# Softmax maxima of the first seven pairs moved into the stage of their sums, in a fused GNN and mixture-of-experts kernel

### What does this kernel compute?

```python
def gat(feat, dist, W, w_att_src, w_att_dst, src, dst):      # feat = layernorm(x)
    ft = (feat @ W).reshape(n, 4, 64)
    e_src, e_dst = (ft * w_att_src).sum(-1), (ft * w_att_dst).sum(-1)
    e = leaky_relu(e_src[src] + e_dst[dst], 0.2)
    ex = exp(e - segment_max(e, dst)[dst])
    a = ex / segment_sum(ex, dst)[dst] * dist
    return segment_sum(ft[src] * a, dst)                     # n x 256
x = x + gat(layernorm(x), ...)
x = x + ffn(layernorm(x))   # sum over 8 experts of gate * (relu(bn(relu(bn(x W1)) W2)) Wo + bo)
```

### What was edited?

The maxima of pairs 0, 1 and 2 are found tile by tile, each tile in a pass of its own (`passes`), in the stage of their sums; both passes run over all of the buffers, and only the tile named is loaded anew. For pairs 3 to 6 one pass for both tiles begins in step 0 of the stage of their sums and ends in step 1; for later pairs nothing is moved. The steps of the other work of pairs 0 to 2 are set anew. The last three parts of the diff are of the bodies of TensorE, ScalarE and VectorE. The gathers of pairs 1 to 3, which waited for events of other engines, now each follow a small iota on GpSimd that waits for the one before it (`rest`); those of pair 4 get that beside their waits.

```diff
+LATE = 7
+RESTED = 5
...
+    def __init__(self, sums, shift_dst, bounds, onehots, residuals, turn, products=None, passes=((None, (0, 1)),), low=True, rush=False):
+        self.sums, self.shift_dst, self.bounds, self.onehots = sums, shift_dst, bounds, onehots
+        self.residuals, self.turn, self.passes, self.low, self.rush = residuals, turn, passes, low, rush
+        self.products = products or {s - 1: chunks for s, chunks in sums.items()}
+
+    def begins(self, s):
+
+        return [(k, tiles) for k, (r, tiles) in enumerate(self.passes) if r is not None and r == s]
+
+    def ends(self, s):
+
+        return self.begins(s - 1)
...
-STEADY = Plan(0, dict(SOON), 1, 3, {3: (0,), 4: (1,), 5: (2,), 6: (3,)}, {5: (0,), 6: (1,)}, 7)
-PLANS = {0: Plan(0, dict(SOON), 1, 3, {3: (0,), 4: (1,), 5: (2,), 6: (3,)}, {5: (0,), 6: (1,)}, 6, low=False),
-         1: Plan(3, {5: (0,), 6: (1, 2, 3)}, 4, 5, {6: (0,), 7: (1, 2, 3)}, {7: (0, 1)}, 8, runs=2, low=False),
-         2: Plan(2, {4: (0, 1), 5: (2, 3)}, 3, 4, {5: (0, 1), 6: (2, 3)}, {5: (0,), 6: (1,)}, 7, runs=1, low=False)}
+USUAL = dict(sums=dict(SOON), shift_dst=1, bounds=3, onehots={3: (0,), 4: (1,), 5: (2,), 6: (3,)}, residuals={5: (0,), 6: (1,)}, turn=7)
+STEADY = Plan(**USUAL)
+PLANS = {0: Plan({2: (0,), 3: (1,), 5: (2,), 6: (3,)}, 5, 6, {5: (0, 1), 6: (2,), 7: (3,)}, {3: (0,), 7: (1,)}, 8,
+                 products={1: (0,), 2: (1,), 4: (2, 3)}, passes=((0, (0,)), (3, (1,))), low=False, rush=True),
+         1: Plan({2: (0,), 3: (1,), 5: (2,), 6: (3,)}, 5, 6, {6: (0, 1), 7: (2, 3)}, {5: (0,), 7: (1,)}, 8,
+                 products={1: (0,), 2: (1,), 4: (2,), 5: (3,)}, passes=((0, (0,)), (3, (1,))), low=False, rush=True),
+         2: Plan({2: (0,), 3: (1,), 4: (2,), 5: (3,)}, 4, 5, {5: (0, 1), 6: (2, 3)}, {4: (0,), 6: (1,)}, 7,
+                 products={1: (0,), 2: (1,), 3: (2,), 4: (3,)}, passes=((0, (0,)), (2, (1,))), low=False, rush=True)}
+for n in range(NATIVE, LATE):
+    PLANS[n] = Plan(**USUAL, passes=((0, (0, 1)),))
...
+def found(g, k):
+
+    return sum(len(plan_of(Pair(n)).passes) for n in range(g.n)) + k + 1
...
+            def rest(row):
+
+                if row:
+                    pool.wait_ge(rested, row)
+                pool.iota(beat[:], [[1, NT]], base=0, channel_multiplier=0).then_inc(rested, 1)
 
             def pace(g, row):
 
-                if g.n in early:
-                    event = early[g.n].get(row)
-                    if event is not None:
-                        pool.wait_ge(*event)
+                if 1 <= g.n < RESTED:
+                    rest((g.n - 1) * 2 * TE + row)
+                if g.n < 4:
                     return
                 f, step, kind, r = Pair(g.n - 3), FROM, 0, row
                 while r >= BEHIND[step % EX][kind]:
...
-                    if late(g) and s == plan.logits:
-                        turn_carry(g)
+                    for k, tiles in plan.ends(s):
+                        turn_carry(g, k)
...
-                    if late(g) and s == plan.runs:
-                        turn_runs(g)
                     if g is not None:
                         for c in plan.sums.get(s, ()):
                             aggregate(g, c)
+                    for k, tiles in plan.begins(s):
+                        turn_runs(g, k)
                     if a is not None and not late(a) and s == 6:
-                        turn_runs(a)
+                        turn_runs(a, 0)
                     if a is not None and not late(a) and s == 7:
-                        turn_carry(a)
+                        turn_carry(a, 0)
...
-                    if late(g) and s == plan.runs:
-                        keep_esrc(g)
-                    if late(g) and s == plan.logits:
-                        exp_logits(g)
+                    for k, tiles in plan.begins(s):
+                        keep_esrc(g, k, tiles)
+                    for k, tiles in plan.ends(s):
+                        exp_logits(g, k, tiles)
...
             def body(f, g, a):
                 plan = plan_of(g)
                 for s in range(EX + 1):
                     run = f is not None and s < EX
-                    if late(g) and s == 0:
+                    if late(g) and not g.begins(1) and s == 0:
                         edge_sum(g)
-                    if late(g) and s == plan.logits:
-                        carries(g)
-                    if g is not None and s == plan.logits:
-                        logits(g)
+                    for k, tiles in plan.ends(s):
+                        carries(g, k)
+                        logits(g, k)
+                    if g is not None and not late(g) and s == 0:
+                        logits(g, 0)
                     if run and s == 0:
                         gates(f)
                     if run and a is not None and s in (0, 2):
                         make_onehot_t(a, s // 2)
-                    if g is not None and not late(g) and s == plan.logits:
-                        weigh(g)
+                    if g is not None and not late(g) and s == 0:
+                        weigh(g, 0, (0, 1))
                     if run and s == 0:
                         gates_sum(f)
                     if g is not None and plan.low:
@@ -1513,8 +1510,8 @@
                             low_part(g, c)
                     if run and s == 2:
                         add_bias(f)
-                    if g is not None:
-                        for c in plan.messages(s):
+                    if g is not None and not plan.ends(s):
+                        for c in plan.products.get(s, ()):
                             messages(g, c)
                     if a is not None and s == plan.shift_dst:
                         shift_dst(a)
@@ -1522,9 +1519,9 @@
                         for u in plan.residuals.get(s, ()):
                             if u == 0:
                                 residual(g, u)
-                    if a is not None and late(g) and s == plan.bounds + 2:
+                    if plan.rush and s == plan.bounds + 2:
                         row_bounds(a)
-                    if a is not None and late(g):
+                    if plan.rush:
                         for u in plan.residuals.get(s, ()):
                             if u == 1:
                                 residual(g, u)
@@ -1535,28 +1532,27 @@
                         for c in plan.onehots.get(s, ()):
                             make_onehot(a, c)
                     if a is not None and not late(a) and s == 6:
-                        runs(a)
-                    if not late(g) and g is not None:
+                        runs(a, 0)
+                    if g is not None and not plan.rush:
                         for u in plan.residuals.get(s, ()):
                             if u == 1:
                                 residual(g, u)
-                        if f is None and s == max(plan.residuals):
-                            norm1(g, 0)
-                            norm1(g, 1)
                     if a is not None and not late(a) and s == 7:
                         edge_sum(a)
-                        carries(a)
+                        carries(a, 0)
                     if run and (s >= 2 or not f.begins(1)):
                         add_y(*before(f, s, 2))
-                    if f is not None and g is not None and not late(g) and s == max(plan.residuals):
+                    if g is not None and not plan.rush and s == max(plan.residuals):
                         norm1(g, 0)
                         norm1(g, 1)
-                    if a is not None and not late(g) and s == plan.bounds:
+                    if a is not None and not plan.rush and s == plan.bounds:
                         row_bounds(a)
-                    if late(g) and s == plan.runs:
-                        runs(g)
-                    if late(g) and s == plan.logits:
-                        weigh(g)
+                    for k, tiles in plan.begins(s):
+                        runs(g, k)
+                    for k, tiles in plan.ends(s):
+                        weigh(g, k, tiles)
+                        for c in plan.products.get(s, ()):
+                            messages(g, c)
 
             over_stages(NP, first, body)
             add_y(Pair(NP - 1), EX - 2)
```

More of the change, by code:

```diff
@@ L88 @@
 class Plan:
[L91 to L100, removed]
@@ L114, in late @@
 def late(g):
-    return g is not None and plan_of(g).runs is not None
+    return g is not None and plan_of(g).passes[0][0] is not None
+def found(g, k):
+    return sum(len(plan_of(Pair(n)).passes) for n in range(g.n)) + k + 1
 def before(f, s, steps):
@@ L243, in gnn_ffn_kernel @@
         h2 = sb("h2", [P, 2, KC, 2, NT])
+        beat = sb("beat", [P, NT], I32)
         bankA, bankB, bankC = bank("bankA"), bank("bankB"), bank("bankC")
@@ L274, in gnn_ffn_kernel @@
         low_ready, low_stored = sem("low_ready"), sem("low_stored")
+        rested = sem("rested")
```

(52 more changed lines are left out.)

### What does the profiler show before the change?

How to read it: one execution, slowest core, us unless ns; L and a number is a source line. 1 busy time by engine, 2 the same in 40 slices (tenths; PEclk the granted TensorE clock), 3 DMA queues, 4 the chain that set the end, 5 groups by cost and what they waited for, 6 DMA issues and landing times.

```text
span 1582.1 us, 23906 instructions
## 1 busy us (share of the span) xinstructions
PE 1476.9 (93%) x8358; PEld 1296.7 (82%) x8358; DVE 1185.7 (75%) x2195; ACT 748.8 (47%) x1341; POOL 1070.8 (68%) x951
## 2 busy tenths in 40 slices
PE   5913798899999999999999999999999999999998
PEld 4712587788888888888888888888888888888887
DVE  6824456488887888888888888888888888888741
ACT  3510223255445555555554555555455555555553
POOL 4166666677777777777778777877887777788000
PEclk9965899999999999999999999999999999999999
DMA  7776434434434434443444444344434334443000
GB/s 212 204 201 209 115 104 111 131 99 123 122 107 134 115 108 128 120 128 101 138 115 116 120 125 120 105 136 117 123 108 136 114 108 128 120 123 88 13 5 10
DMA packets 106069, 187.49 MB, mean 119 GB/s; under 512 B 38357, under 2 KB 70490, under 8 KB 105919
## 3 DMA queue, kind: packets, MB, share of 16 engines
q0 software_dynamic: 44688, 123.13, 28.3%
q1 hardware_dynamic: 60701, 62.29, 13.5%
q10 hardware_dynamic: 560, 0.52, 0.1%
HBM read 172.72 MB, written 14.42 MB: 118 GB/s over the span
## 4 chain that ended last, share of the span: by engine, by line
PE 89%; DVE 4%; POOL 3%; issue 2%; DMA 1%; ACT 1%; SPq 0%; DVEq 0%; ACTq 0%
PE bankH L788 43%; PE bankY L817 21%; PE bankE L747 6%; PE bankE L748 6%; PE bankB L725 3%; PE bankE L740 3%; POOL gath L639 3%; PE bankA L765 1%; PE bankE L667 1%; DVE gath L1389 1%; PE bankA L757 1%; PE bankE L782 1%; DVE stats L1090 1%; DMA gath<-table,src_win 1%; DMA table<-gath 0%
## 5 line engine op out<-in xcount | busy, mean ns | idle before, releaser
L639 POOL DMA_INDIRECT gath<-table,src_win x900 | 1050.4, 1167 | 341.3 <-issue 257.5
L992 ACT ACTIVATE h<-bankH,bn_shift,bn_scale 128x250 f32<-128x250 f32 x800 | 401.6, 553 | 465.5 <-PE bankH L788 465.5
L788 PE MATMUL bankH<-h,w 128*128 128x250 f32 x1600 | 381.0, 380 | 0.0
L788 PE MATMUL bankH<-xT,w 128*128 128x250 f32 x1600 | 379.1, 380 | 1.8 <-ACT xT L978 1.4
L817 PE MATMUL bankY<-wo,h 128*125 128x256 f32 x1600 | 378.7, 379 | 1.1 <-DVE x L1464 1.1
L817 PEld LDWEIGHTS bankY<-wo,h 128*125 128x125 f32 x1600 | 296.5, 188 | 43.5 <-issue 1.4
L788 PEld LDWEIGHTS bankH<-h,w 128*128 128x128 f32 x1600 | 300.8, 192 | 36.0
L788 PEld LDWEIGHTS bankH<-xT,w 128*128 128x128 f32 x1600 | 297.2, 192 | 34.2 <-ACT xT L978 1.1
L1395 DVE TENSOR_TENSOR msg_lo<-gath,msg_hi 128x2340 fp32r<-128x2340 f32 x88 | 228.6, 2598 | 94.1 <-ACT msg_hi L964 94.1
L964 ACT ACTIVATE msg_hi<-gath 128x2340 fp32r<-128x2340 f32 x88 | 189.1, 2149 | 193.7 <-PE bankE L748 193.7
L1464 DVE SCALAR_TENSOR_TENSOR x<-bankY,gate,x 125x256 f32<-125x256 f32 x400 | 173.9, 476 | 123.2 <-PE bankY L817 122.9
(11 more groups left out here) (189 smaller groups left out, 924.6 us busy)
## 6 DMA issues: line engine op xcount, KB each, us to landing
onehot_t<-dst_low SPq DMA_DIRECT2D x48, 576.0 KB, 5.4
gath<-table,src_win POOLq DMA_INDIRECT x900, 2.9
x_res<-in_x SPq DMA_DIRECT2D x25, 250.0 KB
out<-x SPq DMA_DIRECT2D x25, 250.0 KB
table<-gath SPq DMA_DIRECT2D x25, 227.5 KB
w<-in_L_ffn_W SPq DMA_DIRECT2D x8, 512.0 KB, 11.9
gath<-in_x SPq DMA_DIRECT2D x5, 672.0 KB
wo<-in_L_ffn_Wo SPq DMA_DIRECT2D x4, 512.0 KB, 11.7
```

The costliest lines, as they stand in the source:

```text
L639: pool.indirect_dma_start(gath[:, g.slot(u), t, :], None, table, bass.IndirectOffsetOnAxis(src_win[:, g.win, u, t:t + 1], 0)).then_inc(row ...
L788: mm = pe.matmul(target[:, hc * 2 * NT:(hc + 1) * 2 * NT], weights[:, e * KC + c, hc * P:(hc + 1) * P], operand(c), start=(c == 0), stop=( ...
L992: ins = act.activation(target[:, e % 2, hc, :, :].rearrange("p u n -> p (u n)"), source[:, hc * 2 * NT:(hc + 1) * 2 * NT], ACT.Relu, bias= ...
```

### How fast was the old version?

| | |
|---|---|
| measured, median of three | 1580.58 us (1580.32 to 1582.4) |
| profiled execution | 1583.68 us, its span 1582.1 us |
| TensorE matmuls busy | 1476.9 us (93%) |
| VectorE busy | 1185.7 us (75%) |
| ScalarE busy | 748.8 us (47%) |
| GpSimd busy | 1070.8 us (68%) |
| chain that ended last, share of TensorE | 89% |

### What did the forecast say?

TensorE was taken to bound the kernel, with no idle time once stage 2 runs. Gains of 8 and 10 us, 18 in all, against a loss of 28 us gave 10 us slower: 1590 us, between 1577 and 1601 us.

### Faster or slower?

Change in run time: +0.84%.

The changed kernel takes 1594.64 us (median of seven, 1593.94 to 1595.58) against 1580.84 us: a ratio of 1.0084, 95% interval 1.0071 to 1.0097. It is 13.8 us slower. The forecast was 1590 us, between 1577 and 1601 us, and slower.

A forecast was written before the change was run, and what follows sets the result against it.

The forecast's parts named there:

- Ahead of stage 0: Before stage 0, tile 0's sums move into tile 1's gathering; two of four 4.0 us chunks leave the path, gaining about 8 us.
- Stages 0 and 1: In stages 0 and 1, scan waits and matmuls at half clock go, four new passes wait; 10 us of gain.
- the waits of 5.18 and 4.81 us for the scans: TensorE's waits for the scans in stages 0 and 1, both forecast to go.
- about 2.8 us of half clock: Cost of half clock behind the 4.81 us gap; a 4 us gap may do the same.
- four new waits of 1.7 us: Four passes in stages 0 and 1 make TensorE wait for an accumulation and two scans, 1.71 us before.
- The four stages: Stages that sum pairs 3 to 6: each loses 5.7 to 8.5 us, four 23 to 34 us, taken as 28.
- a chain of 15.1 us: In those four stages: carries, logits, accumulation and weighing 7.8 us, then messages 2.55, high part 2.15, low part 2.60 us.
- a stall of about 4 us: TensorE before the first chunk in each of the four stages: some 11 us of work against 15.1 us.
- rows gathered behind an iota: Gathers: rows with an iota of about 0.25 us before them still land in time.
- The total: Whole kernel: 10 us slower, 1590 us; slower by over 0.2% given 0.72.
- The way in which the forecast could have failed: Stalls without the clock's fall, stages 0 and 1 losing nearly all waits: 1575 us; faster by over 0.2% given 0.18.

### Why the prediction of a slower kernel was right, and where its terms were off

**The main cause.** Finding the maxima of pairs 3 to 6 inside the stage of their sums gives TensorE, which had no idle time there, two waits of about 1.7 us (for the scans) and 3.65 us (for the first chunk's messages) in each of four stages, and a stretch at half clock behind them. The stages went from 55.1 to between 62.3 and 64.3 us, 32.0 us in all. With only this part of the change, the kernel took 1604.53 us, against 1580.35 us for the kernel before, measured again beside it; with all of the change but this part, 1568.96 us. So the rest of the change is a gain of 11.4 us, and this part turns it into a loss of 13.8 us (1594.64 us against 1580.84). Its net cost of some 25 us is less than 32.0 us, since it also gives something back in stage 1: the scans of pair 3 leave its end, where TensorE waited 4.8 us for them, and stage 1 took 65.3 us with the part and 71.3 us without.

**Ahead of stage 0: 8 us forecast, 10.07 us measured.** The prediction let the sums of tile 0 vanish under the gathers of tile 1, and they did: they ran from 124.5 to 135.0 us while rows were still arriving. The last sums ended at 156.4 instead of 165.0 us, of which 0.7 us came from a start of the gathers that was that much earlier. What was left out is VectorE's order: before, the last residual (the first layer of stage 0 waits for it) stood behind a one-hot block of 1.33 us, and in the new plan it goes first, which is worth another 1.3 us. Without the earlier start, the earlier end of the sums is 7.9 us, as forecast.

**Stages 0 and 1: 10 us forecast, 3.7 + 9.9 = 13.6 us measured.** The mechanism was right: the waits of 5.18 and 4.81 us for the scans went, and new passes brought waits of their own. The forecast of 10 us is not the sum of its terms, though: 5.18 + 4.81 us of waits and about 2.8 us of half clock, less four new waits of 1.7 us, give 6.0 us. Of the 13.6 us, 7.1 are idle time (in the two stages 7.47 + 7.06 us before, 5.08 + 2.34 us after), and 6.5 are TensorE's busy time, for matmuls at a higher clock: stage 1 ran at a granted clock of 1.00 instead of 0.92. Two things were missed.

The first is that not all four passes waited. Those that begin behind a chunk of sums had no wait at all, because TensorE's 4 us of sums covered the accumulation and the scans. One waited 1.72 us. The first pass of stage 0 waited 3.24 us: TensorE had nothing but the routing matmul ahead of it, until 166.1 us, and VectorE worked on the routing's results first and came to the scans only at 168.48 us. That is 5.0 us of waits for the passes instead of 6.8 us.

The second is the clock. The wait of 5.18 us had a layer at half clock behind it as well (3.54 us), which the forecast left out. And the profiled execution of before had one more stretch at half clock, from the first layer of stage 1 on, worth 3.3 us: from the transposes at its start to the transpose for the scans it took 18.0 us, and 14.7 us for the same work and the same waits in the kernel with only the four pairs moved. The change has the same waits of 1.08 and 0.77 us there and ran at full clock behind them. The kernel with only the four pairs moved keeps the plan of before in this place and ran at full clock too, so about 3.3 of the 13.6 us are not owed to what the change does.

**The four stages: 28 us forecast, 32.0 us measured.** The chain was laid out rightly but for its last link. The forecast was a wait of 1.7 us, about 11 us of TensorE's work against a chain of 15.1 us, and so a stall of about 4 us; the trace has 1.72 us, then 301.76 to 313.6 = 11.8 us of work, a chain of 15.5 us, and a stall of 3.65 us. The chain does not end with the remainder of the messages at 316.50 us, but with VectorE's accumulation of the bias behind it at 317.16 us, for which the first chunk waits too. That the stall came out so near is partly luck: this link of 0.7 us was left out, while the steps up to the messages took 7.4 us instead of 7.8 and TensorE's work 0.8 us more than forecast.

The wait of 5.4 us a stage accounts for 21.5 us. The other 10.5 us are the clock: each stage kept 1.8 to 3.8 us beyond its idle time, at a mean granted clock of 0.95 to 0.97 instead of 1.00. That is 2.6 us a stage on average; the forecast put it between nothing and 2.8 us and, with 28 us in all, took about 1.3 us. This is the term that was too small. Behind the wait of 3.65 us a matmul of the sums took 0.42 instead of 0.28 us. In the run with these four pairs alone the 15 us from the end of the first wait to late in the second had a granted clock of 1.00 and the next 7 us one of 0.76, so the clock stood at 1.2 instead of 2.4 GHz for a part of them. The Trainium skill says in "TensorE: Matmul & The Clock Gate", Part 1 (The HAM clock gate), that the clock has these two states only, and that the same kernel can show a different number of slow matmuls from one execution to the next. On the two states the rows agree: a layer took 1.85 us or 3.54 us, and a matmul of the sums 0.28 or 0.42 us. No trace here shows two executions of one kernel; what this one shows is that four stages of one execution with the same idle time of 5.4 us kept 1.8, 3.0, 1.9 and 3.8 us beyond it.

**The gathers.** The forecast that rows gathered behind an iota (the small operation that now spaces the gathers) would still land in time held: ScalarE waited for no rows in the four stages, and without the iotas the kernel took 1596.74 us, no faster than 1594.64.

**The total.** 10 us slower was forecast. The two traces have 23.7 us gained and 32.0 us lost, 8.3 us; the medians have 13.8 us. The gain was 5.7 us and the loss 4.0 us larger than forecast, so that the two misses nearly cancelled: that the total came so near is luck in part. What stays open are the 5.4 us between the traces' difference and that of the medians: they are the distance of the two profiled executions from their medians (2.8 us above, 2.5 us below), and no row tells in which stages the other executions spent them. The 3.3 us of half clock around the start of stage 1, if the other executions of before went without them, would account for its 2.8 us; that is not shown. The way in which the forecast could have failed, stalls without a fall of the clock, did not come: the clock fell in each of the four stages.

### What carries over to other kernels?

Where one engine is busy all the time, work taken from one stage ahead into the stage that needs it has to be laid out as a chain with the other engine's order in it: take the time from the last wait to the first use on the bottleneck (here 11.8 us), and the sum of the chain with everything that stands between its links on the other engines (15.5 us), and the difference comes once per stage. Where the same engine waits anyway, as for the first rows here, the same move is a gain; so such a change is to be taken apart by stage before it is judged, as one part can hide the other: alone, one was 11.4 us faster and the other 24.2 us slower.

A pass that begins right behind a stretch of the bottleneck's own work (the 4 us of a chunk) cost no wait, and one that begins behind a layer cost 1.72 us: place the step at which an answer is wanted behind work that needs no answer. For the four pairs this was not tried.

### What did the runs show of the hardware?

The same idle time was followed by full clock in some executions and by half clock in others, each of another kernel. At the start of stage 1, TensorE waited 1.08 us, transposed for 0.65 us and waited 0.77 us, in every kernel here. The first layer behind it took 1.93 us in four of the six profiled kernels (the change, the one with the four pairs alone, the one without iotas, the one with the sums one step later), 2.70 us in the kernel before and 3.60 us in the one with pairs 3 to 6 put back. The kernel before, with a window behind that layer:

```profile
240.20 0.65 PE L757 MATMUL bankA<-ident,xn 125*128 125x125 f32 x4 [1.08 <-DVE xn L1421]
241.62 2.70 PE L788 MATMUL bankH<-xT,w 128*128 128x250 f32 x8 [0.77 <-ACT xT L978]
...
244.00:247.00 3.00, 3.00 (x12) 2.72 (x12) 2.25 (x7) 2.51 (x4) 0.80 (x1) 0.50 0.69 254
```

The change:

```profile
228.53 1.93 PE L793 MATMUL bankH<-xT,w 128*128 128x250 f32 x8 [0.77 <-ACT xT L977]
...
231.00:234.00 3.00, 3.00 (x17) 2.68 (x17) 2.72 (x11) 2.94 (x6) 2.66 (x5) 1.00 0.88 285
```

The kernel with the four pairs alone, which has the same work here as the kernel before; there the transpose for the scans began at 258.22 us:

```profile
239.78 0.65 PE L777 MATMUL bankA<-ident,xn 125*128 125x125 f32 x4 [1.08 <-DVE xn L1441]
...
254.46 0.28 PE L727 MATMUL bankC<-ident,prefix 128*8 128x128 f32 x1 [1.72 <-DVE suffix L1347]
```

From 240.20 to 258.22 are 18.0 us, from 239.78 to 254.46 are 14.7 us: half clock cost 3.3 us. The granted clock was 0.50 in the window of before and 1.00 in that of the change.

A wait for the scans of 1.71 to 1.77 us was never followed by slow matmuls in these traces: the layer behind it took 1.86 us each time. An iota of 125 columns between two indirect DMAs took 0.25 us of GpSimd, but lengthened the distance of the DMAs by only 0.13 us (1.38 against 1.25 us): GpSimd leaves 0.30 us between two of them without the iota, and 0.42 us with it, the iota included.
